# Rows reloaded in blocked layout and transposed on VectorE, and x2 normalised inside the attention stage

## The chip, the cores and the metric

One Trainium2 chip, all 8 NeuronCores. Each core works alone on 2 of the 16 sequences; nothing is exchanged. The metric is the device time in microseconds of the slowest core.

## The reference, cut to what matters

For x of 16 sequences x 2048 tokens x 1024 columns:

```python
h = rmsnorm(x, g_attn)
x2 = x + gla(h, Wq, Wk, Wv, Wg) @ Wo         # gated linear attention, 16 heads of 64
h2 = rmsnorm(x2, g_ffn)                      # x2 * rsqrt(mean(x2*x2) + 1e-6) * g_ffn
y1 = layernorm(x + x2 + (silu(h2 @ w1) * (h2 @ w2)) @ w3)     # D_FF = 2736
# routing: groups of 16 tokens, 64 expert slots
logits = y1 @ controller; perm = (logits == max over the group)
inner = relu((perm gathered y1) @ f1 + bias); inter = inner @ f2
out = layernorm(y1 + (inter scattered by perm))
```

## The kernel before, in words

A core has 4096 tokens: NS = 32 tiles of 128 tokens, NT = 8 blocks of 512. Three stages follow each other on every engine, each with its instruction order written out by hand and semaphores between engines.

**Stage A, attention** (`tensor_A`, `vector_A`, `scalar_A`, `gpsimd_A`) is a software pipeline of 37 slots. Slot s projects tile s (q, k, v, gate; written `fproj`, `vproj`), runs the recurrence for tile m = s-4 and the output projection `wout` for tile w = s-5. In a slot TensorE also transposes the tile s+4 of the normalised input (`xtr`: 8 transposes of 128x128 through PSUM), which VectorE normalises (`xnorm`) and evicts (`hevict`). For slots 28 to 31, `xtr` transposes instead the first four tiles of x2, which SyncE has read back from DRAM (`x2early`) and VectorE normalised (`x2norm`), and evicts with the gain g_ffn (`x2evict`). The order in a slot that matters here: TensorE does `ssq` and `ssk` (a 128x512 matmul of squares, L439), and `ssk(2s)` waits for ScalarE's logarithm `lnq(2s)` (L1283). ScalarE's order is gate exponentials, `qcopy`, `sqq`, `kcopy`, `expE`, `sqk`, `ocopy(0)`, `lnq`. VectorE's order is masks and states, scans, `x2half(0)` (x2 = x + PSUM, L945), `dqk(2s)`, `xnorm`, `amask(1)`, states, `hevict`, `x2half(1)`, `dqk(2s+1)`. GpSimd multiplies q and k, adds x + x2 (`XS`, L1554), loads x for tile s-4 (`xwload`), and stages bf16 copies of w1, w2 and w3 in DRAM. SyncE stores x2 and XS, tile by tile. Slots 33 to 36 already do the first 11 of block 0's w1/w2 chunks.

**Stage B, feed-forward**, is a loop over the blocks t = 0..7. For each of FC = 22 chunks mc of D_FF, TensorE does 8 + 8 matmuls of 128x512 (`w12`, L570 and L576), ScalarE SiLU, VectorE the product (`umul`, L1034). During chunks 13 to 21 the next block's four tiles are made: SyncE loads x2 (`x2load`), ScalarE squares (`hsq`), GpSimd takes the root (`hinv`), VectorE scales (`hnorm`, L1008), TensorE transposes (`h2transpose`, L542), VectorE evicts with the gain (`h2evict`, L1013). Then w3 for four tiles (L648): VectorE adds XS and normalises y1, SyncE stores y1 (L1800) and loads the next XS (L1771). TensorE transposes y1 (`y1tr`, L591), two tiles between the w3 groups and two in chunks 2 and 5 of the next block; VectorE copies them (`yevict`, L1038) for the routing logits in chunk 8. GpSimd stages f1 and f2 (`f1stage`, `f2stage`) as bf16 in DRAM once in each of blocks 0 to 3, after the four `hinv` of the block.

**Stage C, experts**: selection matmuls (L715), f1, f2, scatter and the last layernorm. Its first round holds the last y1 transpose, logits and routing.

Of the kernel before, what the change touches and what calls it, by code (L numbers as in the profile page):

```python
# [48 lines left out]
def build_nc():  # L49
# [483 lines left out]
    def h2transpose(e, n):  # L533
        bank = PKB[6]
        e.wait_ge(S["v_hn"], n + 1)
        y = 4 * (n // 4 - 1)
        if n > 0:
            e.wait_ge(S["v_h2"], n)
        if y > 0:
            e.wait_ge(S["v_y1t"], y)  # L540
        for kc in range(NKC):
            i = e.transpose(bank[:, kc * 128:(kc + 1) * 128], HN[n % 2][:, kc * 128:(kc + 1) * 128],  # L542
                            CN["ident"][:, :])
        i.then_inc(S["p_h2"], 1)
# [38 lines left out]
    def y1tr(e, n, h2done):  # L583
        e.wait_ge(S["v_y1"], n + 1)
        if n > 0:
            e.wait_ge(S["v_y1t"], n)
        e.wait_ge(S["v_h2"], min(NS, h2done))
        if n >= NS - 2:
            e.wait_ge(S["v_z"], 2 * NS)
        for kc in range(NKC):  # L590
            i = e.transpose((PKB[4] if n >= NS - 2 else PKB[6])[:, kc * 128:(kc + 1) * 128], Y1[n % 2][:, kc * 128:(kc + 1) * 128],  # L591
                            CN["ident"][:, :])
        i.then_inc(S["p_y1t"], 1)
# [1329 lines left out]
```

## Time and profile before

| | |
|---|---|
| median of 3 runs | 2069.67 us (2063.95 to 2125.2) |
| profiled execution, device time | 2065.52 us |
| its span on the slowest core (core 5) | 2064.0 us |
| the other cores' spans | 2053.6 to 2060.4 us |
| TensorE busy | 1970.0 us, 95% |
| VectorE / ScalarE / GpSimd busy | 1156.1 / 837.2 / 560.8 us |
| stage A, B, C, roughly | 0 to 852, 852 to 1753, 1753 to 2064 us |

The span is from the first to the last instruction of a core; the device time holds 1.5 us more around it. A busy time is the union of the durations of an engine's instructions. Matmuls overlap, so what one costs on TensorE is the distance to the start of the next and not its own duration.

### The profile page before, as it was taken

Reading aid. Unit: us, or ns where it says so; the run is one execution under the profiler, and the core shown is the slowest. Engines: PE = TensorE matmul, PEld = TensorE weight load, DVE = VectorE, ACT = ScalarE, POOL = GpSimd, SP = SyncE. Lnnn points to the kernel's source line nnn. Section 1 sums busy time; section 2 is a strip of 40 time slices with the busy share of each in tenths; the row PEclk is TensorE's granted clock in tenths of the full one; section 3 lists DMA queues with packets and bytes.
Section 4 is the critical chain, followed back from the end, with each engine's and each line's share of the span. In section 5 each row is a group of like instructions: output and inputs, shape, how many; then the busy total and the mean of one; then the engine's idle time right before and its main releaser. Section 6 shows DMA issues by size and latency. Waiting matters only on the chain.

```text
span 2064.0 us, 43732 instructions; the slowest of 8 cores (2053.6 to 2064.0 us)
## 1 busy us (share of the span) xinstructions
PE 1970.0 (95%) x14624; PEld 952.6 (46%) x14624; DVE 1156.1 (56%) x2045; ACT 837.2 (41%) x1519; POOL 560.8 (27%) x743
## 2 busy tenths in 40 slices
PE   5799999999999998999999999999999999899998
PEld 2244444444444444444444444444444444784333
DVE  4757777777787885343333334243333323676776
ACT  4656666666666551202112020201102010786776
POOL 3524444344433332100100000000000001455664
PEclk9999999999999999999999999999999999999999
DMA  9545766745521237390623517000010106436533
GB/s 259 156 65 70 94 93 91 92 68 88 88 60 37 63 110 197 125 144 26 78 62 49 96 19 112 25 23 31 23 41 13 41 2 209 151 116 183 164 136 123
DMA packets 97750, 187.03 MB, mean 91 GB/s; under 512 B 17776, under 2 KB 45552, under 8 KB 95696
## 3 DMA queue, kind: packets, MB, share of 16 engines
q0 software_dynamic: 37504, 74.46, 24.4%
q1 hardware_dynamic: 60032, 109.79, 16.6%
q8 instruction: 126, 2.06, 0.4%
q14 instruction: 88, 0.72, 0.1%
HBM read 192.25 MB, written 75.86 MB: 130 GB/s over the span
## 4 chain that ended last, share of the span: by engine, by line
PE 78%; DVE 8%; issue 5%; DMA 4%; ACT 3%; SPq 1%; DVEq 0%; POOL 0%; ACTq 0%; POOLq 0%
PE PK L570 14%; PE PK L576 14%; PE PK L648 11%; PE PK L334 10%; PE PK L771 5%; PE PK L343 5%; PE PK L353 4%; PE PK L715 3%; PE PK L753 3%; DMA XSL<-xsd 3%; DVE BF L874 2%; PE PK L699 2%; DVE AM L906 1%; PE PK L395 1%; DVE SS L921 1%
## 5 line engine op out<-in xcount | busy, mean ns | idle before, releaser
L1377 ACT ACTIVATE SL<-PK 128x512 bf16<-128x512 f32 (+1 forms) x176 | 105.1, 597 | 762.9 <-PE PK L570 737.0
L1034 DVE TENSOR_TENSOR UB<-SL,PK 128x512 bf16<-128x512 bf16 x168 | 115.3, 686 | 387.7 <-PE PK L576 386.1
L570 PE MATMUL PK<-H,W 128*128 128x512 bf16 x1344 | 317.7, 379 | 0.4 <-issue 0.4
L576 PE MATMUL PK<-H,W 128*128 128x512 bf16 x1344 | 317.5, 379 | 0.0
L648 PE MATMUL PK<-W,UB 128*128 128x512 bf16 x1344 | 298.2, 379 | 3.1 <-DVE ZB L1100 3.1
L576 PEld LDWEIGHTS PK<-H,W 128*128 128x128 bf16 x1344 | 131.5, 98 | 158.6
L648 PEld LDWEIGHTS PK<-W,UB 128*128 128x128 bf16 x1344 | 128.4, 98 | 159.8 <-issue 10.9
L570 PEld LDWEIGHTS PK<-H,W 128*128 128x128 bf16 x1344 | 127.9, 98 | 147.0 <-issue 3.4
L1536 POOL TENSOR_TENSOR QT<-QR,EQ 128x512 bf16<-128x512 bf16 x64 | 75.8, 1184 | 407.6 <-ACT EQ L1295 407.6
L334 PE MATMUL PK<-HT,WQ 128*128 128x512 bf16 x512 | 121.9, 381 | 8.2 <-ACT UF L1241 6.0
L353 PE MATMUL PK<-WO,OT 128*128 128x512 bf16 x512 | 122.8, 383 | 0.7 <-ACT QR L1259 0.6
L343 PE MATMUL PK<-WV,HT 128*128 128x512 bf16 x512 | 122.4, 384 | 0.9 <-issue 0.5
L334 PE MATMUL PK<-HT,WG 128*128 128x512 bf16 x512 | 120.3, 390 | 2.2 <-DVE HT L834 1.6
L334 PE MATMUL PK<-HT,WK 128*128 128x512 bf16 x512 | 121.9, 381 | 0.0
L1100 DVE TENSOR_TENSOR ZB<-PK,XSL 128x512 f32<-128x512 f32 x64 | 44.2, 690 | 133.3 <-PE PK L648 82.6
L1404 ACT CAST SE<-PK 128x512 bf16<-128x512 f32 x160 | 84.3, 593 | 65.8 <-PE PK L715 63.4
L1449 POOL TENSOR_SCALAR stats<-stats 128x1 f32<-128x1 f32 x32 | 7.8, 243 | 371.3 <-ACT HN L1366 371.2
L1562 POOL TENSOR_SCALAR RS<-BAG 128x1 f32<-128x1 f32 x32 | 7.1, 221 | 371.0 <-DVE BAG L1111 371.0
L867 DVE TENSOR_SCALAR UF<-UF 128x512 f32<-128x512 f32 x64 | 38.7, 605 | 92.7 <-ACT UF L1241 92.2
L921 DVE TENSOR_TENSOR SS<-TS,EE 128x256 bf16<-128x256 f32 x128 | 79.8, 624 | 14.0 <-DVE TS L918 0.9
L906 DVE TENSOR_TENSOR AM<-PK,kmaskc 128x512 bf16<-128x512 f32 x128 | 82.0, 681 | 5.3 <-PE PK L378 5.3
L874 DVE TENSOR_TENSOR_SCAN BF<-UF 128x512 f32<-128x512 f32 x64 | 82.2, 1284 | 1.7 <-ACT UF L1245 1.5
(173 smaller groups left out, 3142.3 us busy)
## 6 DMA issues: line engine op xcount, KB each, us to landing
y<-OU SPq DMA_DIRECT2D x32, 512.0 KB, 3.4
w12d<-w POOLq DMA_DIRECT2D x10, 1024.0 KB, 16.3
W<-w12d POOLq DMA_DIRECT2D x5, 2048.0 KB, 11.7
x2d<-permreg SPq DMA_DIRECT2D x32, 256.0 KB, 2.1
xsd<-permreg SPq DMA_DIRECT2D x32, 256.0 KB, 2.5
XSL<-xsd SPq DMA_DIRECT2D x32, 256.0 KB, 3.0
f1d<-f POOLq DMA_DIRECT2D x4, 2048.0 KB, 24.3
f2d<-f POOLq DMA_DIRECT2D x4, 2048.0 KB, 43.4
```

What stands on the lines that cost most here:

```text
L334: i = e.matmul(bank[:, :], wt[:, kc, h * 128:(h + 1) * 128], ht[:, kc, :], start=(kc == 0), stop=(kc == NKC - 1))
L343: i = e.matmul(bank[:, :], ht[:, kc, j * 128:(j + 1) * 128], WV[:, kc, half * 512:(half + 1) * 512], start=(kc == 0), stop=(kc == NKC - 1))
L353: i = e.matmul(bank[:, :], OT[w % 2][:, kc, :], WO[:, kc, half * 512:(half + 1) * 512], start=(kc == 0), stop=(kc == NKC - 1))
L570: i = e.matmul(PK[b1][0:rows, :], W12[:, wslice(0, kc, mc)], H2[t % 2][:, kc, :], start=(kc == 0), stop=(kc == NKC - 1))
L576: i = e.matmul(PK[b2][0:rows, :], W12[:, wslice(1, kc, mc)], H2[t % 2][:, kc, :], start=(kc == 0), stop=(kc == NKC - 1))
L648: i = e.matmul(PZ[half][:, :], UB[:, kc, a * 128:(a + 1) * 128], W3[:, kc, half * 512:(half + 1) * 512], start=(kc == 0 and half == 0), st ...
L771: i = e.matmul(PK[6 + half][:, :], PX[p % 3][:, b, a * 128:(a + 1) * 128], IB[(p * 8 + b) % IBR][:, half * 512:(half + 1) * 512], start=(b ...
L874: e.tensor_tensor_scan(bf[:, :], UF[h % 2][:, :], UF[h % 2][:, :], 0.0, ALU.add, ALU.bypass).then_inc(S["v_scan"], 1)
L906: e.tensor_tensor(AM[g][hh][:, :, :], (PS0, PS1)[hh][:, :].rearrange("p (a n) -> p a n", n=128), CN["maskc"][:, :].rearrange("p n -> p () ...
L921: e.tensor_tensor(SS[g][(cc + 1) % 3][:, :, :], TS[g][:, :, :], EE[mt % 2][:, 2 * mj + c + 1, 4 * g:4 * g + 4].rearrange("p a -> p a ()") ...
L1034: e.tensor_tensor(UB[:, mc, :], SL[k % 2][:, :], PK[b2][:, :], ALU.mult).then_inc(S["v_u"], 1)
L1377: e.activation(SL[k % 2][0:rows, :], PK[w12bank(t, mc)[0]][0:rows, :], AF.Silu).then_inc(S["s_silu"], 1)
```

## The change

- `x2` is squared (`x2sq`), its root taken (`hinv`) and normalised (`hnorm`) inside stage A, one slot after it is made, in place in the tile that is then stored. The four reads, squares, roots and normalisations for the first block and the 28 for the others no longer exist in stage B. SyncE stores x2 only after `hnorm`, behind the store of XS.
- A tile of normalised x2, and a tile of y1, comes back from DRAM by four DMAs instead of one (y1 before did not come back for this). DMA g fills partitions 32g to 32g+31: partition t of it gets, from each of the four 32-token groups q, the 256 columns from 256g. Then one VectorE transpose of 32x32 blocks makes the transposed tile; for x2 a multiplication by the gain in SBUF follows. TensorE's transposes of x2 and y1 are gone.
- The contraction index sits in the new order (column 256g + 32k + r on partition 32g + r), so w1, w2, controller and g_ffn are loaded in that order, each with four DMAs (for w1/w2: 48 staging DMAs instead of 12; 8 instead of 2 for the last 48 columns).
- The last block's logits and routing move from the first to the second round of stage C.
- GpSimd enters stage B without waiting for the stores, and `f1stage`/`f2stage` of block t are no longer behind the block's `hinv`.

```diff
+    def prow(tile, g):
+        return tile[g * 32:(g + 1) * 32, :].rearrange("p (q d) -> p q d", d=256)
+    def drow(dram, n, g):
+        return dram[n * 128:(n + 1) * 128, g * 256:(g + 1) * 256].rearrange("(q t) d -> t q d", t=32)
...
 tensor_A
-            if s < NS:
+            if s + 4 < NS:
                 if gl:
                     e.wait_ge(S["v_kT"], 2 * m + 2)
                 xtr(s + 4)
 tensor_B
-                if t > 0 and mc == 2:
-                    y1tr(e, 4 * t - 2, 4 * t + 4)
-                if t > 0 and mc == 5:
-                    y1tr(e, 4 * t - 1, 4 * t + 4)
-                if t + 1 < NT and mc in (14, 16, 18, 20):
-                    h2transpose(e, 4 * (t + 1) + (mc - 14) // 2)
...
-                if a >= 2:
-                    y1tr(e, 4 * t + a - 2, 4 * t + 8)
-        y1tr(e, NS - 2, NS)
...
 vector_A
             if pj:
                 scan(2 * s + 1)
                 dqk(2 * s)
+            if w > 0:
+                hnorm(e, w - 1)
             if s + 4 < NS:
                 xnorm(s + 4)
-            elif s < NS:
-                x2norm(s + 4 - NS)
...
-                x2evict(s + 4 - NS)
+                    e.wait_ge(S["p_v"], 2 * (NS - 4))
+                h2row(e, s + 4 - NS)
...
+    def hnorm(e, w):
+        e.wait_ge(S["g_br"], w + 1)
+        e.wait_ge(S["g_xs"], w + 1)
+        e.tensor_scalar(X2[w % 2], X2[w % 2], ST[:, 32 + w:33 + w], 32.0,
                         ALU.mult, ALU.mult).then_inc(S["v_hn"], 1)
+    def h2row(e, n):
+        e.wait_ge(S["d_x2l%d" % (n % 2)], 64 * (n // 2 + 1))
+        e.transpose(h2rows(n).rearrange("p k (q t) -> p q k t", t=32), hrow(n)[:, :]).then_inc(S["v_tr"], 1)
+        e.wait_ge(S["v_tr"], n + 1)
+        e.tensor_tensor(h2rows(n), h2rows(n), GF[:, :].rearrange("p c -> p c ()").broadcast_to([128, NKC, 128]),
                         ALU.mult).then_inc(S["v_h2"], 1)
...
+    def yrowtr(e, n):
+        e.wait_ge(S["d_xf%d" % (n % 2)], ypcount(n))
+        e.transpose(yrows(n).rearrange("p k (q t) -> p q k t", t=32), HN[n % 2][:, :]).then_inc(S["v_y1t"], 1)
...
 vector_B
-                if t + 1 < NT and mc in (13, 15, 17, 19):
-                    hnorm(e, 4 * (t + 1) + (mc - 13) // 2)
                 umul(e, t, mc)
-                if t > 0 and mc == 3:
-                    yevict(e, 4 * t - 2)
-                if t > 0 and mc == 6:
-                    yevict(e, 4 * t - 1)
+                if t == 0 and mc == NEARLY + 1:
+                    hnorm(e, NS - 1)
+                if t > 0 and mc == 2:
+                    yrowtr(e, 4 * t - 2)
+                if t > 0 and mc == 5:
+                    yrowtr(e, 4 * t - 1)
...
                 if t + 1 < NT and mc in (15, 17, 19, 21):
-                    h2evict(e, 4 * (t + 1) + (mc - 15) // 2)
+                    h2row(e, 4 * (t + 1) + (mc - 15) // 2)
...
                 if a >= 2:
-                    yevict(e, n - 2)
+                    yrowtr(e, n - 2)
...
 scalar_A
                 kcopy(2 * s)
                 expE(2 * s)
                 sqk(2 * s)
+            if s > LAG_W:
+                x2sq(e, s - LAG_W - 1)
             ka, kb, kc_ = early(s)
...
-            if LAG_W <= s < LAG_W + 4:
-                x2sq(s - LAG_W)
...
+    def x2sq(e, w):
+        e.wait_ge(S["g_xs"], w + 1)
+        e.activation(XW[w % 2], X2[w % 2], AF.Square, accum_out=ST[:, 32 + w:33 + w]).then_inc(S["s_bss"], 1)
...
 gpsimd_A
             elif n >= 2:
-                e.wait_ge(S["g_xs"], n - 1)
+                e.wait_ge(S["s_bss"], n - 1)
...
-                e.dma_start(out=WT[:, :, 0:DFT], in_=w1v[:, :, DFW:DFF]).then_inc(S["d_w12_5"], 16)
-                e.dma_start(out=WT[:, :, 64:64 + DFT], in_=w2v[:, :, DFW:DFF]).then_inc(S["d_w12_5"], 16)
+                for g in range(4):
+                    e.dma_start(out=WT[g * 32:(g + 1) * 32, :, 0:DFT], in_=w1v[g, :, :, DFW:DFF]
+                                ).then_inc(S["d_w12_5"], 16)
+                    e.dma_start(out=WT[g * 32:(g + 1) * 32, :, 64:64 + DFT], in_=w2v[g, :, :, DFW:DFF]
+                                ).then_inc(S["d_w12_5"], 16)
...
+            if s > LAG_W:
+                hinv(e, s - LAG_W - 1)
             if LAG_G <= s < NS:
                 xwload(s - LAG_G)
...
 gpsimd_B
         for t in range(NT):
-            if t + 1 < NT:
-                for i in range(4):
-                    hinv(e, 4 * (t + 1) + i)
...
 sync_prog
+        def hload(n):
             e.wait_ge(S["d_s2%d" % (n % 2)], 16 * (n // 2 + 1))
+            if n < 4:
+                e.wait_ge(S["p_x"], min(NS, NS - 1 + n))
+            if n in (2, 3) or n >= 6:
+                e.wait_ge(S["v_tr"], n - 1)
+            for g in range(4):
+                e.dma_start(out=prow(hrow(n), g), in_=drow(x2d, n, g)).then_inc(S["d_x2l%d" % (n % 2)], 16)
 
         for w in range(NS):
             if w == NS - LAG_W:
                 attn_done(e)
+                hload(4)
+                hload(5)
             if NS - 4 <= w + LAG_W < NS:
+                hload(w + LAG_W + 4 - NS)
             e.wait_ge(S["g_xs"], w + 1)
             e.dma_start(out=xsd[w * 128:(w + 1) * 128, :], in_=XS[w % 2]).then_inc(S["d_ss%d" % (w % 2)], 16)
+            e.wait_ge(S["v_hn"], w + 1)
+            e.dma_start(out=x2d[w * 128:(w + 1) * 128, :], in_=X2[w % 2]).then_inc(S["d_s2%d" % (w % 2)], 16)
...
+        def ypload(n):
+            e.wait_ge(S["d_y1%d" % (n % 2)], 16 * (n // 2 + 1))
+            if n >= 2:
+                e.wait_ge(S["v_y1t"], n - 1)
+            for g in range(4):
+                e.dma_start(out=prow(HN[n % 2], g), in_=drow(y1d, n, g)).then_inc(S["d_xf%d" % (n % 2)], 16)
...
                 e.dma_start(out=y1d[n * 128:(n + 1) * 128, :], in_=Y1[n % 2][:, :]).then_inc(S["d_y1%d" % (n % 2)], 16)
                 if n + 2 < NS:
                     xsload(n + 2)
+                ypload(n)
```

## Rows read from the trace of the kernel before

**Rows 1.** Busy time by stretch, stages A and B: PE, PEld, DVE, ACT, POOL, clock, DMA.
```profile
300.00:400.00 100.00, 99.04 (x858) 48.31 (x858) 77.99 (x156) 64.21 (x121) 43.59 (x44) 1.00 0.68 94
1400.00:1500.00 100.00, 100.00 (x512) 46.59 (x511) 35.21 (x53) 17.28 (x30) 4.73 (x12) 1.00 0.08 23
```

**Rows 2.** Groups by line and form: count, busy us, mean ns, idle before.
```profile
L311 PE MATMUL PK<-kident,XN 128*128 128x128 bf16 x288 | 23.5, 228 | 25.6 <-DVE XN L829 18.3 <-DVE HT L834 5.2 <-issue 0.6
L591 PE MATMUL PK<-kident,Y 128*128 128x128 bf16 x256 | 19.5, 219 | 2.2 <-DVE H L1038 2.2
L1038 DVE COPY H<-PK 128x1024 bf16<-128x1024 bf16 x32 | 21.7, 678 | 0.4 <-PE PK L591 0.4
```

**Rows 3.** Timeline of TensorE, block 4 of stage B: start us, duration us.
```profile
1304.98 0.61 PE L591 MATMUL PK<-kident,Y 128*128 128x128 bf16 x8
1305.42 1.89 PE L570 MATMUL PK<-H,W 128*128 128x512 bf16 x8
```

**Rows 4.** Timeline of VectorE, slot 20 of stage A.
```profile
506.77 0.48 DVE L829 TENSOR_SCALAR XN<-XP,stats 128x1024 bf16<-128x1024 bf16 x1
507.17 1.28 DVE L906 TENSOR_TENSOR AM<-PK,kmaskc 128x512 bf16<-128x512 f32 x2
```

**Rows 5.** Timeline of VectorE and then TensorE, slots 30 and 31.
```profile
740.21 0.48 DVE L815 TENSOR_SCALAR HN<-HN,stats 128x1024 bf16<-128x1024 bf16 x1
...
744.08 1.21 DVE L820 TENSOR_TENSOR H<-PK,gfcol 128x1024 bf16<-128x1024 bf16 x1
745.21 0.67 DVE L945 TENSOR_TENSOR permreg<-permtm,PK 128x512 bf16<-128x512 bf16 x1
...
746.20 3.62 PE L334 MATMUL PK<-HT,WG 128*128 128x512 bf16 x16
```

**Rows 6.** Timeline of TensorE, slot 20.
```profile
500.11 1.89 PE L334 MATMUL PK<-HT,WQ 128*128 128x512 bf16 x8
502.24 0.38 PE L439 MATMUL PK<-SK,kbdm 128*128 128x512 bf16 x1 [0.25 <-ACT LQ L1283]
...
506.83 0.38 PE L434 MATMUL PK<-SQ,kbdm 128*128 128x512 bf16 x1
507.50 0.61 PE L311 MATMUL PK<-kident,XN 128*128 128x128 bf16 x8 [0.29 <-DVE XN L829]
```

**Rows 7.** Timeline of ScalarE, slot 20 and the turn to slot 21.
```profile
501.50 0.60 ACT L1283 ACTIVATE LQ<-PK 128x512 f32<-128x512 f32 x1
...
514.32 1.04 ACT L1213 ACTIVATE XN<-XP 128x1024 bf16<-128x1024 bf16 x1
...
515.36 0.58 ACT L1241 ACTIVATE UF<-PK 128x512 f32<-128x512 f32 x1
```

**Rows 8.** Timeline of TensorE, slot 31, the last that projects.
```profile
759.69 0.38 PE L439 MATMUL PK<-SK,kbdm 128*128 128x512 bf16 x1 [0.79 <-ACT LQ L1283]
```

**Rows 9.** DMA issues: whole run; 1020 to 1042 us; SyncE's timeline; GpSimd's.
```profile
X2L<-x2d SPq DMA_DIRECT2D x28, 256.0 KB, 3.3
...
f2d<-f POOLq DMA_DIRECT2D x4, 2048.0 KB, 43.4
...
y1d<-Y SPq DMA_DIRECT2D x2, 256.0 KB, 9.5
...
1042.59 0.42 SPq L1771 DMA_DIRECT2D XSL<-xsd  x1
...
878.16 0.89 POOL L1570 DMA_DIRECT2D f1d<-f  x1
```

**Rows 10.** Timelines of GpSimd (two DMA issues) and VectorE, slots 31 and 32.
```profile
752.56 0.54 POOL L1462 DMA_DIRECT2D permtm<-x  x1
...
777.72 0.93 POOL L1504 DMA_DIRECT2D WT<-w  x1
...
779.48 1.29 DVE L906 TENSOR_TENSOR AM<-PK,kmaskc 128x512 bf16<-128x512 f32 x2 [1.10 <-PE PK L378]
```

**Rows 11.** TensorE's waits, 860 to 1740 us: total us, times, longest.
```profile
PE PK L648 <- DVE ZB L1100: 3.1, 4, 1.1
```

More of the change, by code:

```diff
@@ L153, in build_nc @@
     UB = sbt("UB", [128, FC, TW], BF16)
-    SL = [sbt("SL%d" % i, [128, TW], BF16) for i in range(2)]
+    SLR = sbt("SLR", [128, 2 * TW], BF16)
+    SL = [SLR[:, i * TW:(i + 1) * TW] for i in range(2)]
+    SLG = SLR.bitcast(F32)[0:NES, :].rearrange("p (g n) -> p g n", n=GRP)
     X2L = [sbt("X2L%d" % i, [128, D], BF16) for i in range(2)]
@@ L312, in xtr @@
                                 CN["ident"][:, :])
-            i.then_inc(S["p_x"] if n < NS else S["p_h2"], 1)
+            i.then_inc(S["p_x"], 1)
         for n in range(4):
@@ L531, in tensor_A @@
                 vproj(P1, 1)
[L533 to L544, printed above, removed]
     def w12(e, t, mc):
@@ L551, in w12 @@
         if t == 0:
-            e.wait_ge(S["d_w12_%d" % (mc // 4)], 48 if mc // 4 == 5 else 16)
+            e.wait_ge(S["d_w12_%d" % (mc // 4)], 16 * 9 if mc // 4 == 5 else 16)
         if mc == 0:
@@ L581, in mbank @@
         return 5 if t == NT - 1 else 7
[L583 to L593, printed above, removed]
     def logits(e, t):
@@ L599, in logits @@
         for kc in range(NKC):
-            i = e.matmul(PK[mbank(t)][hs(kc % 2), :], CTL[:, kc, :], H2[t % 2][:, kc, :],
+            i = e.matmul(PK[mbank(t)][hs(kc % 2), :], CTL[:, kc, :], H2[0 if t == NT - 1 else t % 2][:, kc, :],
                          start=(kc < 2), stop=(kc >= NKC - 2))
@@ L1146, in vector_C @@
                                   ).then_inc(S["v_sel"], 1)
[L1147 to L1148 removed]
                 if it == 0 and a == 7:
+                    yrowtr(e, NS - 2)
+                if it == 0 and a == 15:
+                    yrowtr(e, NS - 1)
+                if it == 1 and a == 3:
                     route(e, NT - 1)
[L1151 removed]
+                if it == 1 and a == 8:
                     ptevict(e, NT - 1)
@@ L1383, in scalar_B @@
                     continue
-                if t + 1 < NT and mc in (12, 14, 16, 18):
-                    hsq(e, 4 * (t + 1) + (mc - 12) // 2)
                 silu(e, t, mc)
+                if t == 0 and mc == NEARLY:
+                    x2sq(e, NS - 1)
     def scalar_C(e):
@@ L1554, in gpsimd_A @@
                 e.tensor_tensor(XS[w % 2], X2[w % 2], xwbuf(w), ALU.add).then_inc(S["g_xs"], 1)
-            if 0 <= w < 4:
-                hinv(e, w)
+        hinv(e, NS - 1)
     def lninv(e, n):
@@ L1736, in sync_prog @@
             e.dma_start(out=CN[k][:, :], in_=dC[k]).then_inc(S["d_c1"], 16)
-        e.dma_start(out=GF[:, :], in_=dW["gf"].rearrange("(c p) -> p c", p=128),
-                    allow_slow_non_contiguous=True).then_inc(S["d_c1"], 16)
+        for g in range(4):
+            e.dma_start(out=GF[g * 32:(g + 1) * 32, :],
+                        in_=dW["gf"][g * 256:(g + 1) * 256].rearrange("(k r) -> r k", r=32),
+                        allow_slow_non_contiguous=True).then_inc(S["d_c1"], 16)
         e.dma_start(out=FBC[:, :], in_=dW["fb"].rearrange("e s f -> (e s) f")
```

130 lines of the change are left out of this document (40 added, 90 removed).

## The prediction

> **What bounds the kernel now.** I read the page's busy times first, then the same by stretch, then the groups of TensorE, and last the timelines around the changed instructions. TensorE is busy 95% of the span, by the table above. In stage B it has no idle time, with VectorE at 35% and ScalarE at 17%; in stage A it is at 99%, but VectorE stands at 78% and ScalarE at 64% [rows 1]. So time taken off TensorE in stage B comes off the end, time added to the other two there costs nothing while it fits, and in stage A both have to be looked at instruction by instruction, since 99% busy can hide short waits in every slot. The change moves work from stage B, where it was free, into stage A, and removes TensorE work mostly in stage B.
>
> The sum is made against the profiled execution: 2065.5 us, span 2064.0. That is 4 us below the median of the three runs, and within what they scatter. A measurement of this kernel can tell about 2%, 41 us, from no change.
>
> **1. TensorE's transposes.** 32 y1 tiles and 32 x2 tiles of 8 transposes go (32 of the 288 of L311 are those of x2) [rows 2]. Their busy time overlaps the next matmul; the distance to the next start is 1305.42 - 1304.98 = 0.44 us a tile [rows 3]. In stage B, ahead of the end of the last w3 group, lie 28 tiles of x2 and 29 of y1: 57 x 0.44 = **-25.1 us**. The last three y1 tiles lie at the turn to stage C; the four x2 tiles of slots 28 to 31 are counted in step 3.
>
> **2. VectorE's new work in stage B.** For a tile of x2 a normalisation and an eviction are replaced by a block transpose and a multiplication; for y1 a copy of 0.68 us [rows 2] by a transpose. No row shows a block transpose. It is a VectorE pass over 128x1024: the fastest such pass here takes 0.48 us [rows 4], one at an element a cycle 1.21 us [rows 5]; shuffling across partitions could double that, so 0.5 to 2.4. I take 1.2, the nearest one in kind, since nothing suggests that a transpose packs elements. The longest stop is then 0.69 + 1.2 + 1.2 = 3.1 us in a pair of chunks of 6.9 us (four groups of eight matmuls at 1.73, the distance of groups in [rows 3, 6]), and TensorE has two bank pairs, so it needs the product only about 5 us late. Even 2.4 us stays covered. Cost 0. The cover ends if a stop, a wait for data included, is over about 5 us.
>
> The trace says 0.44 us for eight TensorE transposes, 55 ns each. The Trainium skill (VectorE: DVE Perf Modes, The three transpose paths) gives 390 ns for a 128x128 transpose on TensorE and 311 ns on VectorE, and recommends TensorE where PSUM will do as target; no run so far has the VectorE one, and for TensorE the row disagrees by seven times, so it decides. With 8 x 311 ns = 2.5 us a tile, an estimate from that page, the sum would rise by some 5 us, in step 4 alone.
>
> **3. The square, root and normalisation in stage A.** ScalarE's square of a tile takes 1.04 us until the next instruction starts, 515.36 - 514.32 [rows 7], and now stands directly ahead of `ocopy(0)` and `lnq(2s)`. Those two run with no gap, and `lnq` ends at 502.10 while TensorE's `ssk` starts at 502.24: it waits for it. By starts, the Q group began at 500.11 and its eight matmuls take 1.73, so 0.40 us are lost there already [rows 6, 7]. `ssk` starts 0.14 us after `lnq` ends in 24 of the 26 slots 6 to 31; the last is [rows 8], with 0.79 idle. So nothing covers the square: +1.04 us in each. Behind it, some comes back. `xtr` waits for VectorE's `xnorm`: 507.50 - 506.83 - 0.22 = 0.45 us are lost in slot 20 [rows 6], 0.30 on average over slots 6 to 27. VectorE's chain to `xnorm` does not shift with `ssk` (ScalarE takes up `lnk(2s)` only after `expE(2s+1)`, `qcopy` and `sqq`, which end later); it shifts by the new `hnorm`, 507.17 - 506.77 = 0.40 us [rows 4], less than 1.04. So the old wait is absorbed and `hnorm` is hidden there: 22 x (1.04 - 0.30), less 0.4 for two slots that had slack, is +15.9. In slots 28 to 31 TensorE also loses the transposes: 4 x (1.04 - 0.44) less 1.3 of old waits, +1.1. Together **+17.0 us**. Late work after it: `hevict` and `x2half(1)` keep 0.6 us ahead of TensorE's next slot. `xwload` now waits for the square and comes some 7 us later, behind the same staging DMA in its queue; its data were 7.8 us or more early in every slot. GpSimd waits for the square before its q product, which needs ScalarE's later output anyway. If ScalarE's place were free, this term would be the 0.40 of `hnorm` in 22 slots less the four transposes, +7.
>
> **4. Slots 28 to 31.** SyncE may load tile n only after it has issued the store of x2 that waits for `hnorm` in the same slot. An issue by SyncE takes 0.32 to 0.42 us [rows 9], so store and four loads are out 2 us after `hnorm`, and a tile lands 2.5 to 3.3 us after its issue: some 4.7 us. VectorE reaches `h2row` 3.5 us after `hnorm` (744.08 less 740.21 and the 0.40 of a normalisation) and waits 1.2; then transpose and multiplication take 2.4 where the eviction took 1.13 [rows 5]. `x2half(1)` so ends near 748.4 instead of 745.8, and TensorE's G group, ready at 746.2 + 0.25, waits 1.9 us. Three turns and a shorter one at slot 32: **+7.4** (0 if loads land in time and the transpose takes 0.5; 14 with 2.4 and a late load).
>
> **5. Slot 32.** GpSimd issues eight DMAs for the last columns of w1/w2 where it issued two of 0.93 us; one of 128 rows takes 0.54 [rows 10], so 8 x 0.6 = 4.8 instead of 1.9, and `hinv(26)` stands behind them, 0.9 us. `hnorm(26)`, ahead of `amask(1)` on VectorE, would be ready near 783.4, and `amask(1)` began at 779.48 [rows 10] with slack to TensorE of about 1 us: **+3.0**. The `hnorm` of slots 33 to 36: +0.5. Everything queued behind on VectorE (states, `x2half(1)`) moves with it.
>
> **6. DMA in stage B.** A tile is now 512 pieces of 512 bytes, not 128 of 2 KB, by four issues, and y1 is read back once more. In quiet stretches a tile lands in 3.3 us [rows 9]; add 1.3 for issues, and the time at hand is 14 us for x2 (chunk 15 to 19) and 16 us for y1 (minus the store that must land first). Covered. While f1/f2 are staged (43 us in each of blocks 0 to 3 [rows 9]), the y1 store takes 9.5 us instead of 2 [rows 9]. The staging moves: it was issued behind `hinv`, at 878 in block 0 [rows 9], and ended in the w3 phase, where a late XS made VectorE and then TensorE wait, 3.1 us in all [rows 11]. Now it starts with the block and ends by chunk 12. **-2.8**. In exchange it meets y1's last tile (due in chunk 5) in blocks 1 to 3 and, with the w3 load, x2's tiles 6 and 7 in block 0. Bounds: 0 if the cover of 5 us holds everywhere, and, if each small piece waits as long as a large one does (4 x 9.5 = 38 us a tile), 100 us. I take **+5**: quarter-size pieces move the same bytes, nearer to the low end.
>
> **7. Turn to stage C.** It hangs on the last y1 on VectorE, not on TensorE; the removed transposes there are idle time, the VectorE transposes cost 0.5 more each: **+0.5**. Logits and routing one round later keep their length.
>
> **Sum:** -25.1 + 17.0 + 7.4 + 3.5 - 2.8 + 5 + 0.5 = +5.5, so 2065.5 + 5.5 = **2071 us**.
>
> **Rivals.**
> *The square finds room.* If `lnq` were no longer last, stage A would cost 7 + 7.4 + 3.5 = 18 and the sum would be 2061; with steps 4 and 6 at their low ends 2049. For it: ScalarE is 36% idle. Against it: the 0.14 us in 24 of 26 slots.
> *Small pieces queue behind the staging.* Slower than before: in blocks 0 to 3 a tile lands more than 19 us after its first issue (14 at hand and 5 of cover), VectorE sits in a transpose, `umul` is late, TensorE stops. At 24 us a tile, block 0 loses 5 for each of two tiles, and blocks 1 to 3 lose 24 - (17.8 - 9.5) - 5 = 11 each: 43 instead of 5, 2109 us; at 38 us 2166. For it: the store's 9.5 us for 128 pieces. Against: the bytes are the same and the w3 phase becomes quiet.
> The Trainium skill (DMA: Bandwidth & Descriptors, Queues, rings and completion order) says that an engine turns between queues packet by packet, several descriptors to a packet. The 9.5 us agree that turns cost; by that rule the rival's price lies between the two bounds.
> *The change does less:* the transposes were in idle time. Excluded by 100% busy in [rows 1] and the distances in [rows 3].
>
> **Chances.** Forecast (2055 to 2086) 0.62; square hidden 0.15; queueing 0.15; something else 0.08. The range takes in the first two and the queueing case up to 24 us a tile nearly: 2042 to 2105. Faster by over 2% needs more than all transposes are worth: 0.02; slower by over 2% is half of the queueing case and some of the rest: 0.11; within 2%: 0.87.
>
> **What the profile would show.** The square between `sqk` and `ocopy(0)`, TensorE idle before L439 near 1.2 us a slot, the slot period 0.7 us longer, stage A 28 us longer. VectorE's transpose near 1.2 us. A block of stage B 3.5 us shorter. No wait before ZB for XS in blocks 1 to 3, short waits for HN in chunk 5 there. Wrong if the slot period stays, if a transpose takes over 4 us, or if VectorE waits for loads by 10 us and more.

## The result, and the profile after

Kernel before 2068.6 us (median), changed kernel **2115.1 us**; the ratio of the undisturbed runs is **1.0231, 95% interval 1.0203 to 1.0258**. Slower by more than 2%, and above the top of the range (2105). The profiled execution took 2110.4 us, 44.9 more than the one before. By stage, from the starts of TensorE's groups (stage A ends with the last `wout`, a block with its last w3 matmul; "slots 6 to 28" is the distance between the first `ssk` of these slots):

| us, slowest core | before | after | difference | forecast |
|---|---|---|---|---|
| slots 6 to 28 | 511.5 | 530.7 | +19.2 | +15.9 |
| slots 28 to 31 | 71.0 | 84.1 | +13.1 | +6.7 |
| rest of stage A | 269.0 | 277.7 | +8.7 | +5.3 |
| stage B | 898.9 | 903.3 | +4.4 | -23 |
| stage C | 313.6 | 312.9 | -0.7 | +0.5 |

(The forecast splits the steps' sums over the stretches: 1.1 of step 3 and 5.6 of step 4 in slots 28 to 31, the rest of step 4 and step 5 behind.)

The slowest core decides the time, and the cores differ. Before, slots 6 to 28 took 508.6 to 509.7 us on the five other cores with full records, and after 529.8 to 531.2 us on all six, so that a typical core lost some 22 us there. Stage B took 880.8 to 896.7 us on the seven other cores of the changed kernel.

Busy time of the two stretches of [rows 1], in the changed kernel:

```profile
300.00:400.00 100.00, 95.30 (x824) 46.62 (x823) 79.39 (x157) 68.08 (x128) 50.21 (x62) 1.00 0.71 89
1400.00:1500.00 100.00, 100.00 (x471) 44.59 (x469) 43.69 (x59) 10.92 (x19) 3.15 (x8) 1.00 0.15 43
```

In stage B away from the staging TensorE is still 100% busy and a block takes 113.6 us where it took 117.2: 3.6 for eight tiles' transposes, as step 1 has it (8 x 0.44). In stage A TensorE fell from 99 to 95%.

TensorE and ScalarE in slot 20, which answer to [rows 6, 7]:

```profile
511.82 1.89 PE L358 MATMUL PK<-HT,WQ 128*128 128x512 bf16 x8
514.79 0.38 PE L461 MATMUL PK<-SK,kbdm 128*128 128x512 bf16 x1 [1.09 <-ACT LQ L1248]
...
519.60 0.61 PE L335 MATMUL PK<-kident,XN 128*128 128x128 bf16 x8
```

```profile
512.55 1.04 ACT L1329 ACTIVATE permtm<-permreg 128x1024 bf16<-128x1024 bf16 x1
513.50 0.19 ACT L1329 ACTIVATION_READ_ACCUMULATOR permtm<-permreg 128x1 f32 x1
513.59 0.56 ACT L1276 CAST OT<-PK 128x512 bf16<-128x512 f32 x1
514.05 0.60 ACT L1248 ACTIVATE LQ<-PK 128x512 f32<-128x512 f32 x1
```

That is the picture forecast: square, `ocopy`, `lnq`, and TensorE's `ssk` 0.14 us behind `lnq`, with 1.09 us idle. It looks like the whole cause of the +19. The experiments say otherwise.

VectorE's waits between 850 and 1760 us (total, times, longest), and then the longest in its timeline beside TensorE's:

```profile
DVE H L1010 <- DMA HN<-y1d: 33.5, 3, 14.2
DVE H L985 <- DMA X2L<-x2d: 17.0, 2, 9.8
```

```profile
1015.72 1.25 DVE L1010 STREAM_TRANSPOSE H<-HN 128x1024 bf16<-128x1024 bf16 x1 [14.18 <-DMA HN<-y1d]
1016.89 1.25 DVE L1006 TENSOR_TENSOR UB<-SLR,PK 128x512 bf16<-128x512 bf16 x2
```

```profile
1017.68 1.87 PE L585 MATMUL PK<-H,W 128*128 128x512 bf16 x4 [8.37 <-DVE UB L1006]
```

The transpose itself is 1.25 us, as forecast. It is the data that come late: SyncE issued the y1 rows at 996.3, 12 us behind the staging of f1 and f2 (984.0), and they were there at 1015.7, 19.4 us later. `umul` stands behind the transpose on VectorE, two are then due at once, TensorE has no free bank and stops for 8.4 us. The eight matmuls behind that stop (the row shows the first four) took 3.57 us in all, where a group of eight is listed with 1.89; the granted clock was 0.50 from 1017.6 to 1021 us, TensorE's lower level. Stop and slower matmuls together are nearly all of the 10.5 us that this block lost. Blocks 0 to 3 took 87.3, 124.1, 122.7 and 114.6 us. DMA issues of that stretch (980 to 1010 us), median to landing, then of a quiet one (1395 to 1460):

```profile
f2d<-f POOLq DMA_DIRECT2D x1, 2048.0 KB, 40.3
X2L<-x2d SPq DMA_DIRECT2D x8, 64.0 KB, 22.3
...
HN<-y1d SPq DMA_DIRECT2D x4, 64.0 KB, 14.1
```

```profile
HN<-y1d SPq DMA_DIRECT2D x12, 64.0 KB, 2.0
X2L<-x2d SPq DMA_DIRECT2D x8, 64.0 KB, 2.0
```

Slot 29, VectorE and then TensorE:

```profile
748.95 1.25 DVE L985 STREAM_TRANSPOSE H<-HN 128x1024 bf16<-128x1024 bf16 x1 [6.54 <-DMA HN<-x2d]
...
751.44 0.68 DVE L917 TENSOR_TENSOR permreg<-permtm,PK 128x512 bf16<-128x512 bf16 x1
```

```profile
752.26 5.17 PE L358 MATMUL PK<-HT,WG 128*128 128x512 bf16 x16 [7.51 <-DVE permreg L917]
```

The load of subtile 1 (a tile of 128 tokens) waits, and so `h2row`, `x2half(1)` and TensorE. The 16 matmuls behind the pause take 5.17 us where they take 3.62 in [rows 5]; the mean granted clock (the last column but two) from 752.3 to 755.5 us is 0.51. This long wait is paid for a second time, at the lower level of the clock:

```profile
752.30:755.50 3.20, 3.20 (x8) 1.10 (x9) 1.36 (x3) 1.23 (x2) 1.86 (x2) 0.51 0.00 0
```

The DMA issues from 730 to 742 us show what stood in the queues beside that load:

```profile
XE<-x POOLq DMA_DIRECT2D x2, 256.0 KB, 7.8
XP<-x POOLq DMA_DIRECT2D x2, 256.0 KB, 10.2
permtm<-x POOLq DMA_DIRECT2D x1, 256.0 KB, 6.0
x2d<-permreg SPq DMA_DIRECT2D x1, 256.0 KB, 7.9
HN<-x2d SPq DMA_DIRECT2D x4, 64.0 KB, 8.2
```

### The profile page after: what moved, and what is told of

The parts are those of the page before. It is cut to its first block, busy times and chain, and to the rows that moved or that the text cites. A ratio compares the mean times of both kernels' runs of the same rounds, so it can differ in the third digit from the quotient of the medians.

```text
span 2108.7 us, 42868 instructions; the slowest of 8 cores (2082.1 to 2108.7 us)
## 1 busy us (share of the span) xinstructions
PE 1959.0 (93%) x14112; PEld 929.9 (44%) x14112; DVE 1229.8 (58%) x2077; ACT 842.3 (40%) x1519; POOL 592.9 (28%) x788
## 3 DMA queue, kind: packets, MB, share of 16 engines
q0 software_dynamic: 38224, 74.46, 22.9%
## 4 chain that ended last, share of the span: by engine, by line
PE 71%; DVE 9%; issue 6%; DMA 6%; ACT 5%; POOL 1%; SPq 1%; DVEq 0%; ACTq 0%; POOLq 0%
PE PK L639 14%; PE PK L585 12%; PE PK L579 11%; PE PK L358 8%; PE PK L757 5%; PE PK L367 5%; PE PK L739 3%; PE PK L377 3%; PE PK L703 3%; DMA HN<-y1d 2%; DVE BF L848 2%; DVE AM L880 2%; PE PK L687 2%; DMA y1d<-Y 2%; DVE SS L895 1%
## 5 line engine op out<-in xcount | busy, mean ns | idle before, releaser
L1339 ACT ACTIVATE SLR<-PK 128x512 bf16<-128x512 f32 (+1 forms) x176 | 105.0, 597 | 788.4 <-PE PK L579 741.5
L1006 DVE TENSOR_TENSOR UB<-SLR,PK 128x512 bf16<-128x512 bf16 x168 | 115.0, 686 | 329.6 <-PE PK L585 325.4
L1501 POOL TENSOR_TENSOR QT<-QR,EQ 128x512 bf16<-128x512 bf16 x64 | 76.3, 1192 | 280.2 <-ACT EQ L1260 280.2
L358 PE MATMUL PK<-HT,WQ 128*128 128x512 bf16 x512 | 122.7, 383 | 4.4 <-ACT UF L1206 2.7
L358 PE MATMUL PK<-HT,WK 128*128 128x512 bf16 x512 | 124.1, 386 | 0.0
L377 PE MATMUL PK<-WO,OT 128*128 128x512 bf16 x512 | 122.7, 383 | 0.7 <-ACT QR L1224 0.7
L1363 ACT CAST SE<-PK 128x512 bf16<-128x512 f32 x160 | 84.1, 593 | 66.5 <-PE PK L703 64.3
L895 DVE TENSOR_TENSOR SS<-TS,EE 128x256 bf16<-128x256 f32 x128 | 93.4, 729 | 13.7 <-DVE TS L892 0.5
L358 PEld LDWEIGHTS PK<-HT,WG 128*128 128x128 bf16 x512 | 50.1, 102 | 75.5 <-issue 27.7
L703 PE MATMUL PK<-PB,YR 128*128 128x128 bf16 x1024 | 70.3, 223 | 13.7 <-DVE SE L1112 7.7
## 6 DMA issues: line engine op xcount, KB each, us to landing
w12d<-w POOLq DMA_DIRECT2D x40, 256.0 KB, 10.5
W<-w12d POOLq DMA_DIRECT2D x5, 2048.0 KB, 10.5
```

Of the source, the lines that this page charges most:

```text
L358: i = e.matmul(bank[:, :], wt[:, kc, h * 128:(h + 1) * 128], ht[:, kc, :], start=(kc == 0), stop=(kc == NKC - 1))
L377: i = e.matmul(bank[:, :], OT[w % 2][:, kc, :], WO[:, kc, half * 512:(half + 1) * 512], start=(kc == 0), stop=(kc == NKC - 1))
L703: i = e.matmul(PK[(0, 2, 6)[n % 3] + kc // 4][:, (kc % 4) * 128:(kc % 4 + 1) * 128], YR[:, tt, kc * 128:(kc + 1) * 128], PB[n % 4][:, :, : ...
L895: e.tensor_tensor(SS[g][(cc + 1) % 3][:, :, :], TS[g][:, :, :], EE[mt % 2][:, 2 * mj + c + 1, 4 * g:4 * g + 4].rearrange("p a -> p a ()") ...
L1006: e.tensor_tensor(UB[:, mc, :], SL[k % 2][:, :], PK[b2][:, :], ALU.mult).then_inc(S["v_u"], 1)
L1339: e.activation(SL[k % 2][0:rows, :], PK[w12bank(t, mc)[0]][0:rows, :], AF.Silu).then_inc(S["s_silu"], 1)
```

## The experiments

Experiments 1 to 8 start from the changed kernel, 9 from number 8, and 10 from number 9. For slots 6 to 28, and the rest, the same starts were used; where records of the slowest core are missing in that stretch, another core stands for it.

**1. The square moved.** ScalarE idled some 2.1 us ahead of `expE(2s)` in most slots, 2.7 in the slot that the expectation names; the square goes there.

```diff
                 kcopy(2 * s)
+            if s > LAG_W:
+                x2sq(e, s - LAG_W - 1)
+            if pj:
                 expE(2 * s)
                 sqk(2 * s)
-            if s > LAG_W:
-                x2sq(e, s - LAG_W - 1)
```

> Base: the changed kernel. One edit: ScalarE's square of X2 (1.04 us and its read-out 0.19) stands between kcopy and expE(2s), where ScalarE idled 2.7 us for VectorE's ED in the slot looked at, and no longer between sqk and ocopy/lnq. Theory 'place of the square': the stretch from slot 6 to slot 28 falls from 530.7 us to 511 to 514 us, TensorE's wait for LQ (37.9 us in 34 waits) falls to 12 to 16 us, and the time falls by 17 to 24 us, to some 2093 us. Rival 'the work itself': VectorE's new scaling (0.49 us) and GpSimd's two small operations a slot are what lengthens a slot; then the stretch stays above 526 us and the time falls by less than 5 us.

Ratio 1.0216 (1.017 to 1.0263), slots 6 to 28 in 530.0 us: nothing came back. TensorE's waits from 150 to 650 us, in the changed kernel and here:

```profile
PE PK L461 <- ACT LQ L1248: 23.5, 20, 2.1
PE PK L335 <- DVE XN L803: 0.2, 1, 0.2
```

```profile
PE PK L335 <- DVE XN L803: 11.2, 20, 0.9
PE PK L461 <- ACT LQ L1248: 3.2, 7, 1.0
```

The wait for `lnq` is gone, and one for VectorE's `xnorm` stands in its place, in each of 20 slots. VectorE's list tells why. First its products `SS<-TS,EE` from 200 to 680 us before and after (count, busy, mean ns), then one slot of the changed kernel on VectorE and on GpSimd:

```profile
L921 DVE TENSOR_TENSOR SS<-TS,EE 128x256 bf16<-128x256 f32 x82 | 56.3, 687 | 8.9 <-DVE TS L918 0.5
```

```profile
L895 DVE TENSOR_TENSOR SS<-TS,EE 128x256 bf16<-128x256 f32 x80 | 66.1, 826 | 8.3
```

```profile
446.42 0.48 DVE L980 TENSOR_SCALAR permreg<-permreg,stats 128x1024 bf16<-128x1024 bf16 x1
446.81 0.48 DVE L803 TENSOR_SCALAR XN<-XP,stats 128x1024 bf16<-128x1024 bf16 x1
447.21 1.28 DVE L880 TENSOR_TENSOR AM<-PK,kmaskc 128x512 bf16<-128x512 f32 x2
448.41 0.42 DVE L892 TENSOR_TENSOR TS<-PK,SS 128x256 f32<-128x256 f32 x1
448.93 1.25 DVE L895 TENSOR_TENSOR SS<-TS,EE 128x256 bf16<-128x256 f32 x1
...
450.81 0.43 DVE L895 TENSOR_TENSOR SS<-TS,EE 128x256 bf16<-128x256 f32 x1
```

```profile
447.63 1.15 POOL L1501 TENSOR_TENSOR QT<-QR,EQ 128x512 bf16<-128x512 bf16 x1 [3.25 <-ACT EQ L1260]
448.75 1.15 POOL L1504 TENSOR_TENSOR KT<-KR,EK 128x512 bf16<-128x512 bf16 x1
```

`hnorm` (L980) delays all that follows by 0.40 us, and the delayed `SS` product now falls into GpSimd's KT product: 1.25 us, with its end 0.3 us behind GpSimd's, where the one at 450.81, with GpSimd idle, takes 0.43. From 200 to 680 us 39 of the 80 `SS` products take over 0.7 us, where 19 of 82 did before, and 38 of the 39 end 0.28 to 0.29 us behind a GpSimd instruction. Four products a slot at 139 ns more each are 0.56 us, on top of the 0.40. The Trainium skill (SBUF — State Buffer, SBUF: two separate sides) says that VectorE and GpSimd take turns at a shared port pair, whole instructions long, and that a VectorE operation with two SBUF inputs needs it. By that rule the `SS` product is held until KT ends; the 1.25 us, and the ends 0.28 to 0.29 us behind GpSimd's, agree.

**2. The scaling moved** to VectorE's idle place ahead of `umin` (2.07 us wide), the square as in the change; SyncE issues the loads of slots 28 to 31 ahead of the x2 store, since `hnorm` comes a slot later.

```diff
+            if w > 1:
+                hnorm(e, w - 2)
             if pj:
                 umin(2 * s)
...
-            if w > 0:
-                hnorm(e, w - 1)
```

> Base: the changed kernel, with the square left where the change has it. VectorE's scaling of X2 (0.48 us) is moved from ahead of xnorm, amask(1) and state(1, .) to the start of the following slot, ahead of umin, where VectorE idled 2.07 us; the row loads of slots 28 to 31 are issued in another order on SP so that nothing waits in a circle. Theory 'VectorE's chain sets the slot': the scaling delays the second half of the slot's VectorE work by 0.48 us and pushes SS<-TS,EE beside GpSimd's QT and KT products (826 ns against 687 ns before); moved, SS is back near 690 ns, and the stretch from slot 6 to slot 28 falls from 530.7 us to 517 to 522 us even with the square on ScalarE's path. Rival 'both are needed': the square alone still holds the slot at 23.8 us, and the stretch stays within 3 us of 530.7.

Ratio 1.0173 (1.0144 to 1.0202), slots 6 to 28 in 525.5 us: 5.2 of the 9 to 14 us expected. `SS` is back at 695 ns as expected; what then holds the slot is TensorE's wait for LQ, still 22.9 us in 20 slots (150 to 650 us). The two rows:

```profile
L895 DVE TENSOR_TENSOR SS<-TS,EE 128x256 bf16<-128x256 f32 x80 | 55.6, 695 | 8.3
```

```profile
PE PK L461 <- ACT LQ L1248: 22.9, 20, 1.5
```

This edit has a second effect, in slots 28 to 31: 76.3 us in place of 84.1. SyncE now issues the rows of subtile 1 at 719.4, 8 us ahead of GpSimd's five x loads (from 727.5); each lands in 2.0 us, and none of the four transposes waits. So a second gain of 7.8 us in this run, most of it from the earlier loads, comes on top of the 5.2 of slots 6 to 28.

**3. Both moved.**

> Base: the changed kernel. Both edits: the square between kcopy and expE(2s), and the scaling ahead of umin of the next slot. With the square alone moved (first experiment) TensorE's waits for LQ went from 25 to 3 us, but waits for XN of 11 us came in and the slot stayed at 23.8 us. Theory 'the two chains are parallel, and each alone holds the slot': only now does the stretch from slot 6 to slot 28 come to 511 to 514 us as before, with waits for XN near 2 us and for LQ near 3. Rival 'something else of the change lengthens the slot (GpSimd's two small operations, the later x loads)': the stretch stays above 524 us.

Ratio 1.0134 (1.0096 to 1.0173), slots 6 to 28 in 515.7 us. TensorE's waits from 150 to 650 us:

```profile
PE PK L461 <- ACT LQ L1248: 8.4, 19, 1.1
PE PK L335 <- DVE XN L803: 2.4, 6, 0.5
```

So, for slots 6 to 28: neither moved 530.7, square moved 530.0, scaling moved 525.5, both 515.7. With both out of the way, the square alone costs 9.8 us and the scaling alone 14.3, the two together 15.0 and not 24. They lie on two parallel chains, and the longer one sets the slot. 515.7 misses the 511 to 514 expected; 4.2 us over the kernel before stay, or 7 over its typical core. TensorE still waits 8.4 us for LQ, where it waited 3.0 before over the same 150 to 650 us, so most of the rest lies on ScalarE's path:

```profile
PE PK L439 <- ACT LQ L1283: 3.0, 7, 0.7
```

**4. The staging moved** from the starts of blocks 0 to 3 to blocks 1 to 4, behind chunk 5.

```diff
-            if t < 4:
-                f1stage(t)
-                f2stage(t)
+            if 1 <= t < 5:
+                e.wait_ge(S["v_y1t"], 4 * t)
+                f1stage(t - 1)
+                f2stage(t - 1)
```

> Base: the changed kernel. One edit: the copies f1d/f2d from DRAM to DRAM are issued in blocks 1 to 4 once the y1 rows of the block before are transposed (after chunk 5), in place of at the start of blocks 0 to 3. Theory 'the row loads queue behind the staging': the row loads land in 2 to 4 us, the waits of 14.2, 9.8 and 8.2 us before VectorE's transposes go, blocks 1 to 3 take 113.6 us like the quiet ones (now 124.1, 122.7, 114.6) and block 0 falls from 87.3 to 79 to 82 us: 25 to 30 us less, about 2088 us. Rival 'small pieces are slow beside anything': the loads stay above 8 us in block 0 beside the W3 loads, the blocks with the staging still take 118 us or more, and less than 10 us comes back.

Ratio 1.0095 (1.0053 to 1.0137), from times of 2080.4, 2081.0 and 2095.1 us; the last is the profiled one, in which stage C, which the edit leaves as it was, took 334.6 us on the slowest core at a granted clock of 0.89. Blocks 0 to 3 took 74.2, 113.6, 113.6 and 113.6 us on every core, the waits are gone, and in the quiet part of a block the rows land in 2.0 us. (Beside the w3 loads of block 0 a tile of x2 still took up to 16 us, and that was in time.) DMA issues from 950 to 1000 us:

```profile
f2d<-f POOLq DMA_DIRECT2D x1, 2048.0 KB, 37.8
HN<-y1d SPq DMA_DIRECT2D x12, 64.0 KB, 2.0
```

Against this kernel the changed one loses 13.1 + 10.5 + 9.1 + 1.0 = 33.7 us in these blocks on its slowest core, and 11 to 27 us on the others.

**5. and 6. Whole rows.** Is it the staging or the pieces? The staging stays at the block's start, and the row loads take 2 KB rows: first in one DMA, then in four of 32 rows, 64 KB each. The tiles are then not in blocks, so that the feed-forward works on values in the wrong order.

```diff
-            for g in range(4):
-                e.dma_start(out=prow(HN[n % 2], g), in_=drow(y1d, n, g))
+            e.dma_start(out=HN[n % 2][:, :], in_=y1d[n * 128:(n + 1) * 128, :])
```

> Base: the changed kernel, staging at the block's start as there. The row loads of x2d and y1d are one DMA of 128 rows of 2 KB each in place of four DMAs of 512-byte pieces (the tiles are then not in blocks, so the feed-forward works on wrongly ordered values; the work on the engines is the same). Theory 'a load queues behind the staging whatever its pieces': VectorE's waits before the transposes stay, blocks 0 to 2 stay above 84, 119 and 116 us. Rival 'the small pieces are what is slow': the loads land in 3 to 6 us, the waits go, blocks 1 to 3 take 114 us, and 15 to 25 us come back.

> Base: the changed kernel, staging at the block's start. The row loads of x2d and y1d stay four DMAs of 64 KB each, but each moves 32 rows of 2 KB (128 KB a quarter of the pieces; again the tiles are not in blocks and the feed-forward works on wrongly ordered values). One DMA of whole rows landed in 10.3 us under the staging, four of 512-byte pieces 19.4 us after the first issue. Theory 'the pieces': four DMAs of whole rows behave as the single one, blocks 1 to 3 take 114 to 116 us and the time is 2075 to 2085 us. Rival 'the number of DMAs, each issued and queued by itself': blocks 1 and 2 stay near 120 us and the time at 2095 us or more.

One DMA: ratio 1.0057 (1.0039 to 1.0075), 2078.8 us, blocks 0 to 3 at 74.3 to 75.6, 113.6 to 117.8, 113.6 and 113.6 to 114.8 us. Four: 1.0103 (1.0087 to 1.012), 2085.4 us; block 1 at 113.6 to 120.1, blocks 2 and 3 at up to 115.4 and 117.5. Loads of one and of four from 980 to 1000 us:

```profile
X2L<-x2d SPq DMA_DIRECT2D x2, 256.0 KB, 15.3
HN<-y1d SPq DMA_DIRECT2D x1, 256.0 KB, 10.3
```

```profile
X2L<-x2d SPq DMA_DIRECT2D x8, 64.0 KB, 12.2
HN<-y1d SPq DMA_DIRECT2D x4, 64.0 KB, 9.3
```

My theory of the fourth experiment, that a load queues behind the staging whatever its pieces, fell as the main cause. Under the same staging the y1 tile that chunk 5 needs is complete 10.3 us after its issue in one DMA of whole rows, 12.3 us after the first issue in four, and 19.4 in four of 512-byte pieces; TensorE's longest waits are 1.3, 3.6 and 8.4 us. Whole rows do wait, too: VectorE stood up to 7.1 us for them. Most of the difference is the size of the pieces (2110 to 2085 us), a smaller part the number of DMAs (2085 to 2079). Small pieces alone are harmless (2.0 us in quiet), the staging alone nearly so.

**7. x loads apart.** GpSimd issued four extra x loads (1 MB) in slot 29; now one each in slots 26 and 27, and two late in slot 30.

```diff
-            if s == NS - 3:
-                for n in range(NS - 4, NS):
-                    xwload(n)
+            if s in (NS - 6, NS - 5):
+                xwload(s + 2)
...
+            if s == NS - 2:
+                xwload(NS - 2)
+                xwload(NS - 1)
```

> Base: the changed kernel. One edit: of the four x loads that GpSimd issues in slot 29, two are issued in slots 26 and 27 and two late in slot 30. Theory 'the rows of subtile 1 queue behind five x loads': hload(1) lands in 2 to 3 us in place of 8.3, VectorE's wait of 6.54 us before its transpose goes, the stretch from slot 28 to slot 31 falls from 84.1 us to about 77 us, and TensorE keeps its full clock there; time 6 to 9 us less. Rival 'the four 512-byte-piece loads are slow by themselves, and only the place in the slot matters': the load still lands 6 us or more after issue, and the time stays within 3 us.

Ratio 1.0203 (1.0185 to 1.0221), slots 28 to 31 in 78.3 us (78 to 80 on the cores with full records), some 6 of the 7 expected; the wait of 6.54 us is 1.5. Two other runs agree that the place in the queues counts here more than the pieces: with the rows issued ahead of the x loads (experiment 2) the stretch took 76.3 us, and with whole rows issued behind them (one DMA) still 81.7 to 83.0. Slot 29:

```profile
740.99 1.25 DVE L985 STREAM_TRANSPOSE H<-HN 128x1024 bf16<-128x1024 bf16 x1 [1.50 <-DMA HN<-x2d]
```

**8. Square, staging and x loads moved together,** and in slot 32 `hinv` ahead of the eight WT loads.

> Base: the changed kernel. The three edits together, and in slot 32 hinv stands ahead of the eight WT loads on GpSimd. If the three causes are separate, the gains add: 20 + 27 + 7 and 3 to 4 for hinv, so 2115 falls to 2055 to 2065 us, below the kernel before (2069). If they hide one another (VectorE's row transposes of 1.24 us as the next bound), less: not under 2075 us.

2070.2 us, ratio 1.0022 (1.0011 to 1.0033): level with the kernel before, where 2055 to 2065 had been expected. Slots 6 to 28 took 529.8 us, since the scaling was still in its place, and that is what lacks: of the expected gain of the square nothing came, of the others about all (2110 less 2070 is 40 us, and 27, 7 and 3 to 4 were expected). With `hinv` first, VectorE's wait of 4.8 us for it in slot 32 is gone, and the stretch from slot 31 to the last `wout` takes 94.1 us in place of 99.5.

**9. The best version:** number 8 with the scaling moved too, and VectorE's row transposes of slots 28 to 31 one slot on, into the same idle place.

```diff
+            if NS - 3 <= s <= NS:
+                h2tr(e, s + 3 - NS)      # ahead of umin: the transpose
...
-            elif s < NS:
-                h2row(e, s + 4 - NS)
+            if NS - 3 <= s <= NS:
+                h2mul(e, s + 3 - NS)     # the multiplication, where hevict stood
```

> Base: the kernel with all three edits and hinv first. Added: the scaling ahead of umin, and the row transpose of slots 28 to 31 moved one slot on, to the same idle place of VectorE (2.07 us wide; transpose 1.24 and scaling 0.48 fit), its multiplication where the transposed x was evicted. Expected: 15 to 18 us less in slots 6 to 28, 6 to 8 us less in slots 28 to 31, 2 to 3 us less behind them; from 2072 us to 2044 to 2050 us, 1% below the kernel before. If the moved work only takes another engine's wait in turn: 2060 us or more.

**2055.0 us, ratio 0.9939 (0.991 to 0.9967)**: faster than the changed kernel, and 0.6% below the one before, which is less than the 2% that count as a change; the expectation was 5 to 11 us lower. Slots 6 to 28 take 515.7, slots 28 to 31 72.1, block 0 74.2 to 74.6 and the others 113.6 us. Against this, slot 31 to the last `wout` is back at 100.6 us from the 94.1 of number 8, and stage C takes 321 us on the slowest core, where it took 313.6 before (313 to 321 over the cores, 310 to 314 before); what lengthened stage C is open.

**10. Two loads later.** In number 9 VectorE waits 6.9 us in slot 33 for the x2 store of subtile 27; the loads of subtiles 4 and 5 stand ahead of it on SyncE, and go behind the last store.

> Base: the kernel with all edits (2055 us). hload(4) and hload(5), which are first used at chunk 15 of block 0, are issued behind the last x2 store and no longer ahead of that of subtile 27. Theory 'eight small loads hold SP's store of subtile 27': VectorE's wait of 6.9 us for that store in slot 33, and the one of 3.7 us of TensorE for KX behind it, go; the stretch from slot 31 to the end of attention falls from 98 to 100 us to 92 to 95 us and the time by 4 to 7 us, to some 2049 us. Rival: the loads come too late for chunk 15 beside the W3 loads, block 0 grows by as much, and nothing is gained.

2069.5 us, ratio 1.0026 (1.0012 to 1.004): 14 us over number 9. VectorE's waits from 780 to 1000 us:

```profile
DVE H L987 <- DMA X2L<-x2d: 17.8, 1, 17.8
...
DVE permreg L917 <- DMA x2d<-permreg: 9.3, 2, 7.3
```

My theory fell, and the rival that I had named came true. The wait for the store stays (7.3), so the eight loads did not cause it. It goes with another edit: VectorE waits for that store 7.2, 7.7, 6.9 and 7.3 us in the four kernels in which the scaling comes a slot later (2, 3, 9 and 10), and at most 1.3 us in all others. The store can only go behind the scaling, and `x2half` two slots on needs its buffer, so this is what the moved scaling costs at the end of stage A. And the small pieces, now beside the 5.4 MB of W3, came 17.8 us too late for chunk 15: block 0 took 89.6 to 93.5 us in place of 74.2. That is the fourth experiment's finding again, with another large transfer.

## Why the prediction was wrong

- **Step 1 (transposes, -25.1): right.** Quiet blocks are 3.6 us shorter. With the staging out of the way, stage B takes 869.4 us (74.2 + 7 x 113.6) against 898.9, -29.5, for which steps 1 and 6 had 25.1 + 2.8.
- **Step 2 (transpose 1.2 us, covered): right,** 1.23 to 1.25 us.
- **Step 3 (+17.0): the size nearly right by luck, the mechanism half wrong.** It read the square as all of it, and took `hnorm` for hidden ("less than 1.04. So the old wait is absorbed and `hnorm` is hidden there"), with 0.40 a slot if the square were free. The runs: square moved, 0.7 us back; scaling alone 14.3 us and not hidden, square alone 9.8 and not 15.9. That `ssk` starts 0.14 us behind `lnq` showed that ScalarE was on TensorE's path. It did not show how close behind VectorE's chain came. And `hnorm` was priced by its own duration, without what it shifts under GpSimd's products (0.56 us a slot more). The rival "the square finds room" had 10 us to give back; experiment 1 gave it its room, and 0.7 us came.
- **Step 4 (+7.4): mis-sized.** It let a tile land 2.5 to 3.3 us after issue. In slot 29 it took 8.2 us beside five x loads, which GpSimd issues there in the kernel before too and which the step did not look for: 6 us, given back in experiment 7, and by the other order on SyncE in experiment 2. The two slots beside it took 26.4 and 26.0 us and slot 29 31.8, from 23.7, 23.8 and 23.5 before; so where no other load was in the way the step held.
- **Step 5 (+3.5):** the wait came (4.0 us for `amask` in slot 32), and the rest of stage A grew by 8.7 where steps 4 and 5 had 5.3. With `hinv` ahead of the eight loads some 5 us came back (experiment 8), so the mechanism was right and 3.0 too low. The late x2 store has no part in it: the changed kernel does not wait for it. The remaining 3 to 4 us are open.
- **Step 6 (+5): the term that made the prediction wrong.** Measured 33.7. I had the mechanism as a rival, with 43 us for 24 us a tile (2109 us), and chose the low end. The tiles of y1 took 19.4, 17.8 and 11.5 us from the first issue in blocks 1 to 3, the two of x2 in block 0 21.3 and 27.2. By the rival's own formula that is 21 us and not 33.7: in block 1 it gives 6 us, where TensorE stopped for 8.4 and then lost 2 more at the lower clock, for which it had no price. That 2110 was measured, where the rival said 2109, is luck, as steps 3, 4 and 5 were too low as well. The choice for the low end rested on "quarter-size pieces move the same bytes". The same bytes did not mean the same time: under the staging four DMAs took 19.4 us in 512-byte pieces and 12.3 in whole rows. The y1 store's 9.5 us in [rows 9] was the nearest row for 128 pieces and proved right for them (10.3); the step should have asked what 512 do, and raised it. The rival's upper price has a slip: by its formula 38 us a tile cost 112 us, 2178 in all and not 2166.
- **"By that rule the rival's price lies between the two bounds"** (the Trainium skill, DMA: Bandwidth & Descriptors, Queues, rings and completion order: engines turn between queues packet by packet, several descriptors each): the runs agree. The 33.7 us lie between 0 and 100, and the 19.4 of a tile between the 9.5 of 128 pieces and four times that. What the prediction had too low was the chance of 0.15.
- **The range** ended at 2105 because the queueing rival was taken in without steps 4 and 5 at their upper ends; slots 28 to 31 and the rest of stage A, 9.8 us over their forecasts, came on top.

## What to carry to other kernels

Where two engines feed a loop with chains of nearly equal length, new work on each costs about the larger of the two and not the sum. To move one of them away gives back nothing (the square, 0.7 us) or only what it has over the other (the scaling, 5.2 us of 15.0); move both, each into a place where its engine idles, and look at what the shifted instructions then run beside and what waits for the moved work. A reload in small pieces cost nothing here in quiet (2.0 us for each DMA), and came in 19.4 us where whole rows came in 10.3 to 12.3, beside a large transfer in another queue; so ask of each which transfers run at its due time, and if one does, move that, not the reload. Removed TensorE time is only kept if nothing behind it waits by more than its banks cover.

## What the runs showed of the hardware

- A 32 by 32 block transpose on VectorE of 128x1024 bf16 takes 1.23 to 1.25 us, about as long as the multiplication by the gain over the same elements (1.21 in [rows 5]).
- Eight TensorE transposes cost 0.44 us of TensorE: eight tiles gone, 3.6 us a block.
- Under a 4 MB copy from DRAM to DRAM, a 256 KB load takes 10.3 us in one DMA of 2 KB rows, 12.3 in four of such rows, and 19.4 us in four DMAs of 512-byte pieces, from the first issue; in quiet each of the four lands in 2.0 us.
- After an idle time of 7.5 us, TensorE's next 16 matmuls took 5.17 us in place of 3.62, the granted clock being at its lower level (1.2 of 2.4 GHz) for part of them (0.51 from 752.3 to 755.5 us).
- A VectorE product with two inputs in SBUF, 0.43 us with GpSimd idle, took 1.25 us beside a GpSimd product of 1.15 us, and ended 0.28 us behind it.
